# Dummy matmuls on TensorE ahead of and between the first tiles of a six-layer decoder kernel

### What is the reference?

```python
qkv = jnp.einsum('btc,fc->btf', x, w_qkv)          # -> q, k, v: 16 heads of 8
scores = jnp.einsum('bhqd,bhkd->bhqk', q, k) * hs ** (-0.5)
p = jax.nn.softplus(scores)
p = p * p * causal
attn = p / (jnp.sum(p, axis=-1, keepdims=True) + 1e-09)
out = jnp.einsum('bhqk,bhkd->bhqd', attn, v)
...
x = _layernorm(x + _L0_attn_ref(...))      # causal attention
x = _layernorm(x + _L0_xattn_ref(...))     # cross attention
x = _layernorm(x + _L0_ffn_ref(...))       # experts
x = _layernorm(x + _L1_attn_ref(...))      # latent attention
x = _layernorm(x + _L1_xattn_ref(...))     # cross attention
x = _layernorm(x + _L1_ffn_ref(...))       # quantised feed-forward
```

### What does the change do?

`awake` issues n matmuls whose result is never read. Thirteen of them, on a buffer that VectorE has just set to zero, are issued in the prologue block, where TensorE had no work; they wait for that memset alone. In the causal stage three more, with the identity as both operands, follow the turn of tile 0 and one that of tile 1, and four precede the wait for the operands of the scores of both tiles. They write into bank 7, which the stage uses from its third phase on. VectorE's wait for its own two memsets now counts to two.

```diff
+def awake(nc, out, operand, n):
+    for _ in range(n):
+        nc.tensor.matmul(out, operand, operand, start=True, stop=True)
+
@@ turn (causal stage)
             nc.tensor.transpose(psXV[:, 0:P], x, m.ident).then_inc(s["xT_psum"].sem, 1)
+            if causal and isinstance(t, int) and t < 2:
+                awake(nc, psOY[:, 0:P], m.ident, 3 - 2 * t)
@@ scores
             wait_before(pe, before, "scores", t)
+            if causal and isinstance(t, int) and t < 2:
+                awake(nc, psOY[:, 0:P], m.ident, 4)
             wait(pe, s["stat_ready"], t + 1)
             wait(pe, s["mov_ready"], t + 1)
@@ prologue block
+            @block.tensor
+            def _(pe):
+                pe.wait_ge(s["memset"], 1)
+                awake(nc, m.bank[7][:, 0:P], m.l_score[:, 0, :], 13)
+
             @block.vector
             def _(dve):
-                nc.vector.memset(m.l_score[:, :, :], 0.0)
+                nc.vector.memset(m.l_score[:, :, :], 0.0).then_inc(s["memset"], 1)
                 nc.vector.memset(m.mask_row[:, :], 0.0).then_inc(s["memset"], 1)
-                dve.wait_ge(s["memset"], 1)
+                dve.wait_ge(s["memset"], 2)
```

### What does the profiler show before the change?

One profiled execution on the slowest core, in us unless ns is written; L12 is line 12 of the kernel. 1 busy time (PEld: TensorE's weight loads), 2 busy tenths in 40 slices (PEclk: granted clock), 3 DMA queues, 4 the chain that ended last, 5 costly groups with the idle time before them and its releaser, 6 DMA issues. The chain is left out here.

```text
span 628.6 us, 16980 instructions
## 1 busy us (share of the span) xinstructions
PE 516.6 (82%) x5938; PEld 416.1 (66%) x5945; DVE 432.2 (69%) x1090; ACT 325.6 (52%) x811; POOL 190.6 (30%) x262
## 2 busy tenths in 40 slices
PE   3889996899999697799969999996899998691055
PEld 2777775688787574476658888875788787430045
DVE  3488884487878469545554556564688888679997
ACT  2588883355656441233225454541555656578824
POOL 2466652343434103456520000002344543000000
PEclk9999995699999778899979999995899999896579
DMA  4430000000000000000000000000000000000002
GB/s 128 150 133 14 13 13 14 18 20 26 21 21 4 3 0 2 0 2 0 1 10 14 11 14 8 17 0 14 23 25 24 21 17 2 2 0 1 0 1 67
DMA packets 17857, 13.33 MB, mean 21 GB/s; under 512 B 1618, under 2 KB 17042, under 8 KB 17812
## 3 DMA queue, kind: packets, MB, share of 16 engines
q1 hardware_dynamic: 17812, 12.74, 6.7%
HBM read 8.01 MB, written 1.05 MB: 14 GB/s over the span
## 5 line engine op out<-in xcount | busy, mean ns | idle before, releaser
L1208 POOL TENSOR_TENSOR e_hid<-e_gated,e_relu 128x512 f32<-128x512 f32 x32 | 40.6, 1267 | 53.5 <-DVE e_gated L1323 51.3
L1084 PEld LDWEIGHTS bank<-body_sb,e_hid 128*128 128x128 f32 x288 | 38.1, 198 | 21.4 <-issue 13.4
L530 DVE TENSOR_REDUCE rowmax<-bank 128x8 f32<-128x512 f32 x64 | 43.9, 685 | 9.2 <-PE bank L353 9.2
L1185 ACT ACTIVATE e_relu<-bank 128x512 f32<-128x512 f32 x36 | 21.5, 597 | 53.2 <-PE bank L1062 44.1
L139 POOL TENSOR_TENSOR xb<-X,made_bias 128x128 f32<-128x128 f32 x32 | 14.5, 454 | 103.2 <-DVE r L149 92.6
L1323 DVE TENSOR_TENSOR e_gated<-e_relu,bank 128x512 f32<-128x512 f32 x32 | 22.0, 686 | 33.1 <-PE bank L1072 21.3
L1084 PE MATMUL bank<-body_sb,e_hid 128*128 128x128 f32 x288 | 39.4, 283 | 2.3 <-DVE r L1295 1.8
L1062 PE MATMUL bank<-e_xTc,body_sb 128*128 128x512 f32 x72 | 38.6, 619 | 0.8 <-DVE e_gated L1323 0.5
L353 PEld LDWEIGHTS bank<-a_mov,a_stat 64*128 64x128 f32 x512 | 38.3, 210 | 1.1
L353 PE MATMUL bank<-a_mov,a_stat 64*128 64x128 f32 x512 | 38.1, 294 | 0.0
L682 PE MATMUL bank<-f,l_score 128*128 128x128 f32 x256 | 36.3, 291 | 0.5 <-ACT f L759 0.5
(11 more groups left out here) (252 smaller groups left out, 1429.3 us busy)
## 6 DMA issues: line engine op xcount, KB each, us to landing
xs<-X SPq DMA_DIRECT2D x56, 64.0 KB, 1.8
body_sb<-in_body SPq DMA_DIRECT2D x3, 954.0 KB, 5.2
kvT<-in_ctxT SPq DMA_DIRECT2D x32, 64.0 KB, 1.9
out<-X SPq DMA_DIRECT2D x4, 256.0 KB, 2.3
body_sb<-in_body SPq DMA_DIRECT2D x1, 953.5 KB, 5.0
X<-in_x SPq DMA_DIRECT2D x1, 896.0 KB, 7.1
mid_sb<-in_mid SPq DMA_DIRECT2D x1, 448.0 KB, 3.4
head_sb<-in_head SPq DMA_DIRECT2D x1, 422.0 KB, 3.4
```

The source lines that it names most:

```text
L530: nc.vector.tensor_reduce(m.rowmax[:, r, :], psS[r][:, :].rearrange("p (x k) -> p x k", k=T), AX.X, ALU.max).then_inc(s[f"max_done{r}"].se ...
L1084: mm = nc.tensor.matmul(psY[:, t * D:(t + 1) * D], m.hid[:, n % DEEP, t * P:(t + 1) * P], w2, start=(j == 0 and t == 0), stop=(j == MM - 1 ...
L1208: nc.gpsimd.tensor_tensor(m.hid[:, n % DEEP, :], a, m.relu[:, n % DEEP, :], ALU.mult).then_inc(s["hid_ready"], 1)
```

### How fast was the old version?

| what | value |
|---|---|
| median of three executions | 630.5 us |
| the profiled execution: its own time, its span | 630.45 us, 628.6 us |
| mean granted TensorE clock of the span | 0.914 |
| busy: PE, DVE, ACT | 516.6, 432.2, 325.6 us |
| memset of l_score on VectorE | 1.03 to 1.94 us |
| last work of the prologue (VectorE, L1802) | 7.50 to 7.79 us |
| ScalarE's table load at the start of the causal stage | 8.06 to 9.34 us |
| the turns of the first five tiles start at | 8.10, 15.31, 21.78, 28.36, 33.37 us |
| granted clock in 94 to 96, 96 to 98, 98 to 100 us | 1.00, 0.84, 0.50 |

### What happened to the run time?

Faster: a run takes 0.99% less time than it did.

The changed kernel took 624.88 us (median of six executions, 624.1 to 625.11) against 630.5 us before, a ratio of 0.9901 with a 95% interval of 0.9882 to 0.9921: 5.6 us, or 0.9%, faster. The profiled execution has a span of 623.3 us, 5.3 us less than before.

The account below looks back on a forecast made before the run. The prediction took the causal stage's first slots to be bound by a path through TensorE at 1.2 GHz. Savings of 1.5 + 1.7 + 1.6 = 4.8 us, nearly all on the path, led to 625.9 us, range 621.5 to 631.0.

Parts of the forecast that it names:

- The sum: Causal stage's first three slots: savings of 1.5, 1.7 and 1.6 us at 2.4 GHz, 4.8 us together, nearly all on the path.
- the third slot: Slot 2 of the causal stage: 0.15 us saved on the turn, 0.5 on projection, 1.0 on scores, entered as 1.6 us.
- The zeros: 13 prologue matmuls from about 2 us: free if ended by 8.1 us; if they raise the clock, the first slots shorten.
- The identity matmuls: Fillers in the first slots: an estimated 0.3 us each at 2.4 GHz, fitting into waits for ScalarE and GpSimd.
- The strongest way to the other side: Prologue and first tiles: clock not raised, fillers take 0.5 to 0.6 us and overrun waits, 632.3 us; no separate chance given.
- Later falls: Clock drops such as at the change of stages near 97 us may shift with the earlier start, 2 to 3 us either way.

### Why was the prediction right, and where it was off?

The main cause of the 5.6 us: the first three tiles run with TensorE at 2.4 GHz instead of 1.2. A projection takes 0.71 us in place of 1.22, a tile's scores 1.05 us in place of 1.91, from tile 0 on; the first three slots (a slot runs from the turn, or transpose, of one tile to that of the next) are 5.01 us shorter, the fourth 0.23, and the sixteenth tile is turned 5.28 us earlier. The whole gain takes both parts of the change. With the zeros alone the kernel took 629.87 us against 630.3 before, with the identity matmuls alone 627.35, with both 624.88 and, repeated, 624.64.

- The sum. The prediction took 1.5 + 1.7 + 1.6 = 4.8 us for the three slots from the durations at the two levels of the clock. The trace gives 1.53 + 1.69 + 1.79 = 5.01. The path and the sizes were right; the third slot was put 0.2 us too low, and the 0.23 us of the fourth were left out. The median came out at 624.88 us where 625.9 was forecast.
- The zeros. They were expected to be free if they ended by 8.1 us: they end at 7.37, having sped up at about 6.6. That zeros would raise the clock was uncertain, and they did. The Trainium skill says in "TensorE: Matmul & The Clock Gate", section "What's actually happening", that the default state is throttled and activity releases the throttle; the trace agrees, from 1.2 GHz at 2.0 us to 2.4 at about 6.6 (one matmul instruction every 0.21 us, then every 0.11). With four zeros in place of 13, and no identity matmuls, the turns took 0.45 us again and the kernel 631.63 us.
- The identity matmuls, three and one behind the turns of the first two tiles and four ahead of the scores of each. The prediction priced them as fillers that fit into waits and gave them no part in the sum: it let the whole saving hang on whether the zeros raise the clock. They did fit (0.28 to 0.29 us each, where 0.3 was estimated), but that the zeros are enough was wrong, and the sum was right only because the change also held what keeps the clock up. With the zeros alone the clock rose in the traced execution, but fell again at 10.2 us, after 0.64 and 1.28 us of idle time around the first turn, and stayed at 1.2 GHz until 37.5 us. That gave back everything. With only the fillers ahead of the scores beside the zeros the clock was down from 11.1 to 14.5 us in the traced execution, and the median was 626.05 us; with only those behind the turns it was down from 11.7 to 28.8 us in the slowest of ten, and the median was 629.53.
- The strongest way to the other side was put as zeros that don't raise the clock, with fillers that overrun their waits, at 632.3 us. Without the zeros the fillers did run at the slower level in slot 0, at 1.49 and 2.08 us for three and four, and delayed the first scores by 0.5 us against the kernel before (13.55 against 13.07 us). The fillers behind the first turn, whose overrun was put at 0.4 us, delayed the projection by 0.1 us only (9.77 against 9.68). But the fillers left no idle time behind the first turn, the clock rose at 14.1 us instead of 29.1, and the kernel took 627.35 us, less than before. The case as priced left out that the clock can rise earlier through fillers that overrun their waits.
- Later falls were allowed 2 to 3 us either way. In the profiled pair the fall at the change to the cross stage moved with the work, from 97.4 to 92.0 us, and lasted 24 us in both, so it changed nothing. In another execution of the changed kernel the next fall, at the experts' stage, lasted 27 us instead of 14, and that execution took 627.97 us. There the fall at the cross stage was the shorter one, 17 us instead of 24: the execution was 2.6 us ahead behind the cross stage and 3.0 us behind after the experts'. The allowance was of the right size, and it is spread between executions; a shift of the median by it isn't shown. This spread also enters the 2.5 us between the medians of the fillers alone and the whole change: two executions, one of each, with later falls of equal length, differ by 1.2 us, nearly all of it there by the sixteenth tile.

### What carries over to other kernels?

Where a stretch starts with TensorE at half its clock and its matmuls lie on the path, work that is thrown away can be worth it, if it lies in time that something else holds. Raising the clock is half of the job: fill also the engine's first idle times after it, or the rise can be given back (zeros alone: 629.87 us against 630.3 before), and judge each such filler by the windows' granted clock behind it. Fillers in the idle times alone already gave 3.0 of the 5.6 us. Take several executions, since the places where the clock falls later spread one program's time by several microseconds (623.44 to 627.97 us here).

### What did the runs show of the hardware?

- The same matmuls on zeros, all from 2.0 us, raised the clock at different times: by the starts of the single instructions at 4.9, 6.1, 6.6 and 6.8 us in four profiled executions, and between 7.5 and 8.2 us in a fifth. Two of the five (6.1 and 6.6 us) are of the same program.
- After a fall the clock can stay low for long with TensorE busy. With the zeros alone it stayed at 0.50 from 10.2 to 37.5 us, with TensorE busy throughout from 24 to 36 by the records. Other slow stretches lasted 3.4, 14, 17, 24 and, in another execution, 27 us.
- The granted clock in the records reads 1.00 from the start of a trace until its first change. In the kernel before, the projections at 16 us took 1.22 us under a granted clock of 1.00, and at 116 us the same 1.22 us under 0.50. So the mean over the span says little on such a change: it was 0.914 before and 0.913 after, though 21 us of the tiles' work at the lower level (8.1 to 29.1 us) had gone.
- Matmuls whose operands are all zero raised the clock: behind 13 of them the first turn took 0.30 us instead of 0.45, and behind four, which ended at 4.1 us, it took 0.45.
